# The out-product of the attention gate beta, moved from VectorE to TensorE in a four-layer graph network

### Which function is being tuned?

```python
def _L1_gnn_ref(edge_state, lg_edge_index, angle_emb, ...):
    ...                                   # q, k_e, v_e, alpha, a = exp(alpha - max)
    z = jax.ops.segment_sum(a, dst, num_segments=N)
    attn = a / z[dst]
    out = jax.ops.segment_sum(attn[:, :, None] * v_e, dst, num_segments=N)
    out = out.reshape(N, H * D)
    x_r = edge_state @ Wskip + bskip
    beta = jax.nn.sigmoid(jnp.concatenate([out, x_r, out - x_r], axis=-1) @ Wbeta)
    out = beta * x_r + (1.0 - beta) * out
    ...                                   # layer norm of out, gamma, beta
    return edge_state + jax.nn.relu(out)
```

### Which lines change?

TensorE transposes each normalised group (7 transposes into two PSUM banks), ScalarE copies it to SBUF, and TensorE multiplies each block, as the stationary operand, by the weight vector as a single column; the 49 results stand in one PSUM bank. Two groups are in flight. The weight vector itself is made a column by one more transpose and copy. VectorE's 7 multiplications and 7 reductions go; its 7 sweeps for `x_r - out` now start behind the normalisation, 5 of them before the wait for the dot products and 2 behind it.

```diff
+        DOT = banks(6)[:, 0:BLOCKS]
+        def dot_place(g):
+            return banks(2 * (g % 2), 2)[:, 0:GROUP * P].rearrange("p (b f) -> p b f", f=P)
+        def dot_pe(pe):
+            def turn(g):
+                pe.wait_ge(sem("att_out"), g + 1)
+                pe.wait_ge(sem("out_copied"), g)
+                for j in range(GROUP):
+                    last = nc.tensor.transpose(dot_place(g)[:, j, :], w[:, g * GROUP + j, :], ident[:])
+                last.then_inc(sem("out_turned"), 1)
+            def multiply(g):
+                pe.wait_ge(sem("out_copied"), g + 2)
+                for j in range(GROUP):
+                    last = nc.tensor.matmul(DOT[:, g * GROUP + j:g * GROUP + j + 1], stage_t[g % 2][:, j, :], w_out_beta[:], start=True, stop=True)
+                last.then_inc(sem("beta_out"), 1)
+            pe.wait_ge(sem("att_out"), 1)
+            nc.tensor.transpose(banks(7)[:, 0:P], biases[:, BIASES.index("L1_Wbeta_out"), :], ident[:]).then_inc(sem("out_turned"), 1)
+            turn(0)
+            for g in range(GROUPS):
+                if g + 1 < GROUPS:
+                    turn(g + 1)
+                multiply(g)
+        def dot_act(act):
+            act.wait_ge(sem("out_turned"), 1)
+            nc.scalar.activation(w_out_beta[:], banks(7)[:, 0:1], ACT.Copy).then_inc(sem("out_copied"), 1)
+            for g in range(GROUPS):
+                act.wait_ge(sem("out_turned"), g + 2)
+                if g >= 2:
+                    act.wait_ge(sem("beta_out"), g - 1)
+                nc.scalar.activation(stage_t[g % 2], dot_place(g), ACT.Copy).then_inc(sem("out_copied"), 1)
...
-            def weigh_out(g):
+            def to_skip(g):
                 dve.wait_ge(sem("att_out"), g + 1)
-                nc.vector.tensor_tensor(group(h, g), group(w, g), bias("L1_Wbeta_out", GROUP), ALU.mult).then_inc(sem("out_weighed"), 1)
-
-            def sum_out(g):
-                dve.wait_ge(sem("out_weighed"), g + 1)
-                nc.vector.tensor_reduce(stat[:, 0, ds(g * GROUP, GROUP)], group(h, g), AX.X, ALU.add).then_inc(sem("beta_out"), 1)
+                nc.vector.tensor_tensor(group(t, g), group(t, g), group(w, g), ALU.subtract).then_inc(sem("mix_out"), 1)
...
-            for n in range(GROUPS + 2):
-                if n < GROUPS:
-                    normalise(n)
-                if 0 <= n - 1 < GROUPS:
-                    weigh_out(n - 1)
-                if 0 <= n - 2:
-                    sum_out(n - 2)
+            for g in range(GROUPS):
+                normalise(g)
+            dve.wait_ge(sem("h_moved"), 32)
+            for g in range(GROUPS - 2):
+                to_skip(g)
             dve.wait_ge(sem("beta_out"), GROUPS)
-            nc.vector.tensor_tensor(stat[:, 0, :], stat[:, 0, :], stat[:, 6, :], ALU.add).then_inc(sem("beta_dve"), 1)
-            dve.wait_ge(sem("h_moved"), 32)
-            for g in range(GROUPS):
-                nc.vector.tensor_tensor(group(t, g), group(t, g), group(w, g), ALU.subtract).then_inc(sem("mix_out"), 1)
+            nc.vector.tensor_tensor(stat[:, 0, :], DOT, stat[:, 6, :], ALU.add).then_inc(sem("beta_dve"), 1)
+            for g in range(GROUPS - 2, GROUPS):
+                to_skip(g)
```

More of the change, by code:

```diff
@@ L235, in program @@
         w_skip_beta, b_skip_beta = sb("w_skip_beta", [P, 1]), sb("b_skip_beta", [P, 1])
+        w_out_beta = sb("w_out_beta", [P, 1])
         w_logit = sb("w_logit", [P, 8])
@@ L2197, in _ @@
             tail_act(act)
+            dot_act(act)
             beta_act(act)
@@ L2254, in _ @@
             tail_pe(pe)
+            dot_pe(pe)
             p_sage1.pe(pe)
```

### What did one profiled run look like?

One profiled execution on the slowest core, in us unless ns is written; L12 is line 12 of the kernel. 1 busy time (PEld: TensorE's weight loads), 2 busy tenths in 40 slices (PEclk: granted clock), 3 DMA queues, 4 the chain that ended last, 5 costly groups with the idle time before them and its releaser, 6 DMA issues.

```text
span 6597.9 us, 89978 instructions
## 1 busy us (share of the span) xinstructions
PE 4161.3 (63%) x24308; PEld 3135.3 (48%) x24309; DVE 2856.4 (43%) x9255; ACT 1261.4 (19%) x3168; POOL 2505.7 (38%) x2529
## 2 busy tenths in 40 slices
PE   0000000059999975777777772999999677777775
PEld 0000000036656674655565652666666556656655
DVE  3343333451131244666666668312213344444445
ACT  0000000100010021222222223200001233333334
POOL 6666766300000035555555530000000455555553
PEclk6555555579999977878878875999999655555555
DMA  9811111035555545666666651455554333332232
GB/s 361 299 46 45 38 51 45 7 107 193 191 171 190 170 124 169 183 175 185 186 181 184 187 170 35 157 191 174 172 190 149 83 81 81 81 81 80 80 80 67
DMA packets 547608, 897.12 MB, mean 136 GB/s; under 512 B 99459, under 2 KB 401573, under 8 KB 541111
## 3 DMA queue, kind: packets, MB, share of 16 engines
q1 hardware_dynamic: 429558, 614.86, 29.4%
q0 software_dynamic: 106912, 224.30, 12.7%
q10 hardware_dynamic: 10912, 55.32, 2.3%
HBM read 734.69 MB, written 159.48 MB: 136 GB/s over the span
## 4 chain that ended last, share of the span: by engine, by line
PE 49%; issue 20%; DVE 14%; another core or an unknown queue 9%; ACT 4%; DVEq 2%; DMA 1%; ACTq 1%; SPq 1%; POOL 0%; POOLq 0%
PE ps L822 25%; DVE work L618 4%; PE ps L1940 4%; PE ps L1488 3%; PE ps L431 3%; PE ps L1490 3%; PE ps L1501 3%; PE ps L1021 2%; DVE work L1978 2%; PE ps L1461 1%; PE ps L829 1%; PE ps L1926 1%; PE ps L1467 1%; DVE acc L454 1%
## 5 line engine op out<-in xcount | busy, mean ns | idle before, releaser
L1349 POOL DMA_INDIRECT work<-tab_kv,src_col x624 | 644.3, 1033 | 1639.0 <-PE ps L1021 1128.1
L1881 POOL DMA_INDIRECT work<-tab_gate,src_col x416 | 397.7, 956 | 1554.6 <-DMA tab_gate<-logits 1245.7
L497 POOL DMA_INDIRECT d_adj<-logits,address x782 | 781.1, 999 | 366.7 <-issue 252.0
L822 PE MATMUL ps<-hw 128*128 128x384 bf16 x5096 | 856.3, 328 | 41.1 <-DVE hw L801 33.8
L822 PE MATMUL ps<-hw,work 128*128 128x384 bf16 x5096 | 845.1, 326 | 0.0
L2232 PE MATMUL ps<-work 128*128 128x49 f32 x2 | 0.6, 418 | 1237.1 <-DVE work L2329 1237.1
L822 PEld LDWEIGHTS ps<-hw 128*128 128x128 bf16 x5096 | 500.9, 98 | 368.5 <-issue 33.3
L822 PEld LDWEIGHTS ps<-hw,work 128*128 128x128 bf16 x5096 | 498.8, 98 | 318.2
L875 DVE TENSOR_TENSOR work<-work,ps 128x128 f32 (+1 forms) x208 | 59.9, 288 | 1280.6 <-ACT work L854 1279.9
L2232 PEld LDWEIGHTS ps<-work 128*128 128x128 f32 x2 | 0.5, 313 | 1237.5 <-issue 1237.5
L431 PE MATMUL ps<-work 128*128 128x132 f32 x1664 | 437.6, 444 | 193.6 <-issue 130.1
(11 more groups left out here) (436 smaller groups left out, 6352.4 us busy)
## 6 DMA issues: line engine op xcount, KB each, us to landing
hw<-d_adj SPq DMA_DIRECT2D x104, 800.0 KB, 4.3
work<-d_adj SPq DMA_DIRECT2D x104, 800.0 KB, 4.4
d_adj<-acc SPq DMA_DIRECT2D x52, 1568.0 KB
hw<-d_adj SPq DMA_DIRECT2D x104, 768.0 KB, 4.2
work<-d_adj SPq DMA_DIRECT2D x104, 768.0 KB, 4.3
work<-attr_dram SPq DMA_DIRECT2D x832, 64.0 KB
hw<-d_keys ACTq DMA_DIRECT2D x49, 1024.0 KB
hw<-d_value SPq DMA_DIRECT2D x192, 256.0 KB
```

The source lines that it names most:

```text
L497: pool.indirect_dma_start(d_adj, bass.IndirectOffsetOnAxis(address[:, tile:tile + 1], 0), counts[:, tile:tile + 1], None).then_inc(adj_out ...
L822: last = nc.tensor.matmul(at, adj_half[2 * s + hf][:, k, :], xs[:, b, :], start=b == 0, stop=b == BLOCKS - 1)
L1349: pool.indirect_dma_start(kv_rows[r][:, at % U, :], None, tab_kv, bass.IndirectOffsetOnAxis(src_col[:, at:at + 1], 0)).then_inc(rows_in[r] ...
L1881: pool.indirect_dma_start(gate_rows[n // PARTS % 2][:, n % PARTS * U + at % U, :], None, tab_gate, bass.IndirectOffsetOnAxis(src_col[:, at ...
```

### What were the times without the change?

| what | value |
|---|---|
| time, median of 3 | 6581.88 us (6562.59 to 6588.58) |
| profiled execution: time, span | 6599.69 us, 6597.9 us |
| TensorE, VectorE, ScalarE, GpSimd busy | 63%, 43%, 19%, 38% of the span |
| mean granted TensorE clock | 0.725 |
| stretch of the change | about 4018 to 4050 us of the span |

### Did it help?

Change in run time: +0.24%.

The kernel after takes 6608.24 us, the kernel before 6590.95 us (medians of 42 runs each): 1.0024 times as long, 95% interval 1.0015 to 1.0032, or about 16 us more (10 to 21). This ratio, like those of the experiments, is taken over all the runs and not from the two medians, which differ by 17 us here. The change stays within 0.5%, but on the other side of the forecast.

The account below looks back on a forecast made before the run. TensorE's dot products were taken to set the stretch's end: 4022 + 8 + 8 + 1 = 4039, with the skip's part and two sweeps 4041.5 against 4049.2, 7 to 8 us off 6582, so 6575 us, between 6561 and 6588.

Parts of the forecast that it names:

- no change within 0.5%: Whole kernel: time stays within 0.5% of before, chance 0.93, against faster 0.04 and slower 0.03.
- the gain that didn't come: Changed stretch: its end moves from 4049.2 to 4041.5 us, 7 to 8 us less, kept by the whole kernel.
- the mechanism: Changed stretch: fourteen VectorE sweeps (14 us) go, TensorE's dot products set the end, ScalarE's 0.89 us copy hides under them.
- strongest way to slower: Changed stretch: waits keep TensorE's clock low, products end at 4053, sweeps at 4055, kernel 6588 us; slower had chance 0.03.
- 1 us a group for handovers: Slower case in the changed stretch: each of seven groups costs 3.4 us plus 1 us of handover.
- the loads that had been left out: TensorE's products in the stretch: weight loads for seven put at 0.80 us at the upper clock, about 1.6 at the lower.
- one chain: After the stretch, up to the next products: one chain through VectorE and ScalarE, so the gain stays, 0.1% of 6582.

### Why was the prediction wrong?

The forecast was 6575 us, 0.1% less than before, with 6561 to 6588 as its range, and no change within 0.5% as the likeliest. Measured was 0.24% more, 6608 us: within 0.5%, above the range, and on the slower side. Of the 33 us between 6575 and 6608, 9 lie in the base (the kernel before took 6582 us as a median of three runs and 6591 of 42), 7 are the gain that didn't come, and 17, by the medians, the loss that came. In what follows the stretch is the part from the first normalisation of the attention's result to the inverse of `1 + exp`, 28.9 us before and 35.1 after.

**In the stretch the mechanism was right.** The prediction said that after VectorE's fourteen sweeps had gone the dot products on TensorE would set the end, with ScalarE's copies hidden. Both hold: the copy takes 0.92 us of a group's 4.37, and VectorE idles 20.2 us for the last product.

**Its strongest way to slower came in the stretch, for another reason.** It had the clock stay low because of waits between turning, copying and multiplying, with 4.4 us a group and the last product 32 us after the first normalisation. Measured were 4.37 and 32.3 us, but there were no such waits: TensorE was busy in 30.95 of 31 us. The numbers fit by luck: 1 us a group for handovers, which didn't come, took the place of the loads that had been left out.

**The larger miss: a cost outside the stretch, put at nothing.** The prediction said that all that follows the stretch is one chain, so that the stretch's difference is the kernel's, and it took the rest of the program as unchanged without a reason. The traces give +6.2 us in the stretch and -1.8 in VectorE's loop of additions and statistics behind it, 4.4 us; the kernel lost 16 (10 to 21). So the main part of the measured loss, about 12 us (6 to 17), is not there.

The main cause of the measured outcome is TensorE's added work, by a cost outside the stretch. With VectorE's sweeps as before and 98 operations of TensorE, 49 transposes and 49 products, made beside them for nobody, the kernel took 1.0025 of before (1.0014 to 1.0037), 16 us more, with the stretch at its old 28.9 us. In the kernel after, the stretch at the lower clock adds 4 us. That there is such a cost is shown; where it falls and how it comes about is not.

For the last edge loop, over 1100 us later, as the place speak two things. With that loop cut to 4 of 52 turns, the kernel after took 5316 us and the kernel before 5323; their difference is good to some 13 us, too little room for a loss of 12 us ahead of the loop on top of the 4 from the stretch. In the trace with unread work the loop had the busy times of before and took 21 us longer. Against it stands that the loop is as long in the trace of the kernel after as in that of the kernel before, 1362 and 1361 us, and took 1379 us in the kernel before with only its buffers moved. In the eight profiles of whole kernels it took from 1361 to 1387 us from first to last addition, so 12 us can't be read from any pair of them.

The new column of weights also moves the buffers behind it by 32 bytes in each partition. That is unlikely to be the cause, but isn't excluded: with the column allocated last the kernel after still took 1.0020 of before (1.0006 to 1.0033), and the kernel before with only the shift 1.0005 (0.9990 to 1.0021). The number of instructions ahead of the loop isn't enough by what was measured: as many at the program's start gave 1.0002 (0.9988 to 1.0017), though in another set of runs, whose kernel before took 6567 us in place of 6593, so a difference between the sets isn't excluded. Open remains whether it is where TensorE's added instructions stand or when they run. Eight additions of that loop take anything between 7 and 17 us; a small shift in what goes before may change which pattern of turns it falls into. That was argued only.

The sizes also speak for one hidden cost in all variants with the added work. With 128 columns stretch and loop behind give -7.5 us, measured +5 (-5 to +15); with bf16 products -15.9, measured -10 (-20 to +1); with the column last +4.4, measured +13 (+4 to +22). Each is 6 to 12 us above its sum, with about 10 us of uncertainty.

### What carries over to other kernels?

Before work is moved onto an idle TensorE, ask which clock it will get there, and don't take it from a stretch whose matmuls are wider: here, with f32 products of one column, it kept the lower level for 31 us, and 128 columns in the same loads took 11.9 us off. Count the loads of an f32 product as two when rows are read. And where the expected gain is a thousandth of the kernel, a long loop elsewhere whose length varies can outweigh it, so time the whole in many runs and don't trust one pair of traces.

### What did the runs show of the hardware?

- The granted clock stayed at 0.50 through 31 us in which TensorE was busy for 30.95 us with transposes and one-column f32 products; with 128-column products it went to 1.00 after 5.4 us. The Trainium skill, TensorE: Matmul & The Clock Gate, Part 1: The HAM clock gate, tells of two levels, 1.2 and 2.4 GHz, beside a third of 1.95 GHz for a die with three or more busy cores. The windows of this kernel on one core agree, with means of 0.50 and 1.00 away from a change.
- In the kernel with bf16 products the clock rose 2.7 us after the first transpose, with nothing but transposes made in that stretch until then; in the same kernel with the last edge loop cut it rose after 5.7 us, with 14 one-column bf16 products among the transposes.
- At the upper level seven f32 products with 128 columns took 14 loads in 1.64 us, seven bf16 products with one column 7 loads in 0.24 us.
- The same loop of additions and statistics on VectorE took 3.7 us a turn before and 3.5 after the change in the code ahead of it, through the gaps before its instructions.
- The last edge loop did the same busy work (TensorE 1000.7 and 1000.5 us) in spans 21 us apart, and took between 1361 and 1387 us in eight profiles.
